# Weight tables in TensorE's matmuls: rows 1,184 words apart that begin 28 words into their tiles

## The chip, the cores and the metric

The kernel runs on one core of one Trainium2 chip. What counts is the device time of one execution in microseconds (us), as the median of several runs. Before the change it is 536.01 us (three runs, 535.65 to 536.07).

## What is computed

Two adapter layers with residuals, on 64 sequences of 64 tokens of 1,024 features in float32, 4,096 rows in all. Cut to what matters:

```python
# layer 0: a rank-16 adapter per sequence
x = x + einsum('bnr,bor->bno', einsum('bni,bri->bnr', x, B[ids]), A[ids])
# layer 1: a dense matrix, and a mixture of 8 rank-16 adapters, the two best weighted per token
base   = einsum('btd,od->bto', x, W)              # 1024 x 1024
logits = einsum('btd,ed->bte', x, Wr) + 5 * onehot(language)
gates  = top-2 softmax of logits, 0 elsewhere     # 8 per token
h      = einsum('btd,erd->bter', x, A1)           # 8 x 16 = 128 per token
x = x + base + 2 * einsum('bter,bte,eor->bto', h, gates, B1)
```

Nearly all the work is the product of x after layer 0 with 1,160 columns: 128 of A1, 8 of Wr, and 1,024 of W.

## The kernel before

The rows are cut into 32 tiles of 128 (T = 32). The 1,024 features are contracted in C = 8 chunks of 128. The right-hand side of layer 1 lies in SBUF for the whole run as two tables, `w_hi` and `w_lo`, each of 128 partitions x 8 chunks x NW = 1,160 words of 4 bytes: columns 0 to 127 are A1, 128 to 135 are Wr, 136 (NH) to 1,159 are W with the identity added for the residual. `w_hi` holds the values rounded to the matmul's format fp32r, `w_lo` the rest, and x after layer 0 is split into `x1_hi` and `x1_lo` in the same way. Three products, hi by hi, hi by lo and lo by hi, give nearly full precision. The adapters B1 of the second layer lie in `lb_hi` and `lb_lo`, 1,024 words per partition.

A PSUM bank takes 512 columns, so the 1,160 columns are done in three parts (`PARTS`): 0 to 511, 512 to 835, 836 to 1,159, that is 512, 324 and 324 columns in the banks `O[0]` to `O[2]`. One part is 8 chunks x 3 products = 24 matmuls; a chunk of x is the stationary operand, a row piece of a table, `w[:, c, lo:hi]`, is the moving one. This is `make_part`, line 466; for the first tile, `first_part`, line 455, does the same 72 matmuls between the transposes that fill the tables. `add_lora`, line 479, adds three matmuls per part with the gated adapter values (`gt_hi`, `gt_lo`) against `lb_hi`, `lb_lo`: 376 columns for part 0, where only W's columns get them, and 324 for the other two.

The order on each engine is written out by hand, with waits on semaphores. Per tile n from 1 on, TensorE does: for every second n the small products `make_bx` of layer 0 for two later tiles (line 367); part 0; `add_l0` (line 385) for tile n + 1; part 1's matmuls 0 to 17; a transpose of the gated values (line 355); the rest of part 1; part 2's matmuls 0 to 11; `add_lora` of parts 0 and 1; part 2's matmuls 12 to 23; `add_lora` of part 2. VectorE chooses and weighs the experts, splits x and transposes; ScalarE rounds, and copies the finished parts out of PSUM (`out_part`, line 638); GpSimd issues the gathers of layer 0's adapters; SyncE issues the loads of x and the stores.

In the prologue the tables are filled block by block: TensorE transposes 128 rows of W, ScalarE writes `w_hi` from PSUM (`w_hi_part`, line 567), and VectorE or ScalarE writes `w_lo` (`w_lo_part`).

The lines that the change touches:

```python
    REST = (NW - BANK) // 2
    PARTS = [(0, BANK), (BANK, BANK + REST), (BANK + REST, NW)]
...
        w_hi = sb("w_hi", [P, C, NW], F32R)
        lb_hi = sb("lb_hi", [P, D], F32R)
...
                    mm = pe.matmul(O[part][:, 0:hi - lo], xs[:, n % 2, c, :], w[:, c, lo:hi],
                                   start=(k == 0), stop=(k == K3 - 1), skip_group_check=True)
```

Of the kernel before, what the change touches and what calls it, by code (L numbers as in the profile page):

```python
# [6 lines left out]
F32R = mybir.dt.float32r  # L7
# [5 lines left out]
P = 128  # L13
LANG_BIAS = 5.0
BANK = 512
SQ = 32
# [3 lines left out]
def two_adapter_layers(nc, x, adapter_ids, lang_ids, l0_A, l0_B, l1_W, l1_Wr, l1_A, l1_B, out):  # L20
    NB, S, D = x.shape
# [4 lines left out]
    BR = BPT * R  # L26
    C = D // P
    CB = BANK // P
    HB = C // CB
    F = D // NQ  # L30
    ER = E * R
    NH = ER + E
    NW = NH + D
    REST = (NW - BANK) // 2
    PARTS = [(0, BANK), (BANK, BANK + REST), (BANK + REST, NW)]
    NP = len(PARTS)
    K3 = 3 * C
    Q = P // 2
    NWB = D // P
    G = P // SQ  # L40
    assert ER == P and BR == SQ and HB == 2 and REST % 2 == 0 and F == SQ * C and D == SQ * SQ


    x_rows = x.rearrange("b s d -> (b s) d")
# [9 lines left out]
    with ExitStack() as ctx:  # L54
        def sb(name, shape, dt=F32):
            return ctx.enter_context(nc.sbuf_tensor(name, shape, dt))
# [4 lines left out]
        def sem(name):  # L61
            return ctx.enter_context(nc.semaphore(name))

        w_hi = sb("w_hi", [P, C, NW], F32R)
        w_lo = sb("w_lo", [P, C, NW], F32R)
        lb_hi = sb("lb_hi", [P, D], F32R)
        lb_lo = sb("lb_lo", [P, D], F32R)
        ident = sb("ident", [P, P])
        minus_ident = sb("minus_ident", [P, P], F32R)
        expert_no = sb("expert_no", [P, E])  # L70
# [900 lines left out]
```

## Time and profile before

| | |
|---|---|
| median of three runs | 536.01 us (535.65 to 536.07) |
| the profiled execution | 535.63 us |
| its span, first to last instruction | 533.8 us |
| TensorE busy | 522.1 us (98%), 3,500 matmuls |
| VectorE, ScalarE, GpSimd busy | 325.5, 210.7, 173.5 us (61, 39, 32%) |
| mean granted clock of TensorE | 0.997 |
| DMA | 60.42 MB, 113 GB/s over the span |

The page is of one profiled execution. A busy share counts the time in which at least one instruction of the engine is under way. Matmuls are pipelined: a matmul's recorded duration runs on while the next ones have begun, so the time that one costs in a row of them is the distance between two starts. The loop over tiles 1 to 31 begins some 43 us into the span.

### The profile page before, as it was taken

Reading aid. Unit: us, or ns where it says so; the run is one execution under the profiler, and the core shown is the slowest. Engines: PE = TensorE matmul, PEld = TensorE weight load, DVE = VectorE, ACT = ScalarE, POOL = GpSimd, SP = SyncE. Lnnn points to the kernel's source line nnn. Section 1 sums busy time; section 2 is a strip of 40 time slices with the busy share of each in tenths; the row PEclk is TensorE's granted clock in tenths of the full one; section 3 lists DMA queues with packets and bytes.
Section 4 is the critical chain, followed back from the end, with each engine's and each line's share of the span. In section 5 each row is a group of like instructions: output and inputs, shape, how many; then the busy total and the mean of one; then the engine's idle time right before and its main releaser. Section 6 shows DMA issues by size and latency. Waiting matters only on the chain.

```text
span 533.8 us, 9378 instructions
## 1 busy us (share of the span) xinstructions
PE 522.1 (98%) x3500; PEld 477.6 (89%) x3500; DVE 325.5 (61%) x829; ACT 210.7 (39%) x493; POOL 173.5 (32%) x162
## 2 busy tenths in 40 slices
PE   6899999999999999999999999999999999999997
PEld 5788899998999999899999989999898999989897
DVE  4888676755567665556765555686555668555321
ACT  4646433425344242524424353442435344343311
POOL 6462322334322343432134342323433222341100
PEclk9999999999999999999999999999999999999999
DMA  8933523444332344333244433324443333421101
GB/s 333 319 100 107 147 89 90 124 129 129 92 117 85 95 128 129 125 94 110 69 120 128 129 112 96 101 79 129 128 126 107 96 100 89 129 88 41 41 40 41
DMA packets 30865, 60.42 MB, mean 113 GB/s; under 512 B 4316, under 2 KB 20060, under 8 KB 30820
## 3 DMA queue, kind: packets, MB, share of 16 engines
q1 hardware_dynamic: 24144, 38.81, 24.1%
q0 software_dynamic: 6656, 20.98, 13.8%
q8 instruction: 28, 0.46, 0.4%
q14 instruction: 17, 0.14, 0.1%
q10 hardware_dynamic: 20, 0.03, 0.0%
HBM read 43.02 MB, written 16.78 MB: 112 GB/s over the span
## 4 chain that ended last, share of the span: by engine, by line
PE 87%; DVE 8%; DMA 2%; ACT 2%; issue 1%; ACTq 0%; DVEq 0%
PE o_bank L466 71%; PE o_bank L479 8%; PE x_bank L385 4%; PE b_bank L367 3%; DVE a_raw L743 1%; DMA b_in<-in_L_cond_B_dram,b_run 1%; DVE x_bank L725 1%; DVE w_lo L700 1%; DVE x_lo L700 1%; PE b_bank L355 1%; ACT bx_pair L614 1%; DMA ids<-in_itok_B_dram 0%; DVE b_raw L736 0%; PE o_bank L455 0%; DVE top_no L803 0%
## 5 line engine op out<-in xcount | busy, mean ns | idle before, releaser
L466 PE MATMUL o_bank<-w_hi,x_hi 128*128 128x512 f32 (+1 forms) x744 | 258.0, 347 | 0.0
L466 PE MATMUL o_bank<-w_hi,x_lo 128*128 128x512 f32 (+1 forms) x744 | 252.5, 339 | 0.0
L466 PE MATMUL o_bank<-w_lo,x_hi 128*128 128x512 f32 (+1 forms) x744 | 251.8, 338 | 0.0
L296 POOL TENSOR_TENSOR a_t<-a_raw,a_t 64x1024 fp32r<-64x1024 f32 x30 | 72.0, 2399 | 283.8 <-ACT a_t L587 283.8
L466 PEld LDWEIGHTS o_bank<-w_hi,x_hi 128*128 128x128 f32 x744 | 140.2, 188 | 12.7 <-issue 3.0
L466 PEld LDWEIGHTS o_bank<-w_hi,x_lo 128*128 128x128 f32 x744 | 139.9, 188 | 10.9
L466 PEld LDWEIGHTS o_bank<-w_lo,x_hi 128*128 128x128 f32 x744 | 140.2, 188 | 10.0
L596 ACT COPY xt<-x_bank 128x512 f32<-128x512 f32 x64 | 37.6, 588 | 122.0 <-DVE x_bank L725 118.9
L725 DVE STREAM_TRANSPOSE x_bank<-x_in 128x512 f32<-128x512 f32 x60 | 67.4, 1168 | 0.0
L271 POOL DMA_INDIRECT a_in<-in_L_cond_A_dram,a_run x64 | 60.9, 951 | 19.2 <-issue 19.2
L743 DVE STREAM_TRANSPOSE a_raw<-a_in 128x1024 f32<-128x1024 f32 x32 | 64.1, 2002 | 0.0
L638 ACT COPY out_sb<-o_bank 128x324 f32<-128x324 f32 (+1 forms) x96 | 39.7, 452 | 59.1 <-PE o_bank L479 59.1
L796 DVE SCALAR_TENSOR_TENSOR logit<-is_lang,o_bank 128x8 f32<-128x8 f32 x32 | 5.1, 160 | 89.5 <-PE o_bank L466 89.5
L629 ACT ACTIVATE expd<-top 128x1 f32<-128x1 f32 x32 | 9.4, 295 | 96.7 <-DVE top L799 96.7
L614 ACT COPY bx_pair<-bx_half 32x128 f32<-32x128 f32 x120 | 35.6, 297 | 23.7 <-DVE bx_half L763 21.5
L700 DVE TENSOR_TENSOR x_lo<-x_bank,x_hi 128x512 fp32r<-128x512 f32 x64 | 40.9, 680 | 0.7 <-ACT x_hi L621 0.7
L277 POOL DMA_INDIRECT b_in<-in_L_cond_B_dram,b_run x32 | 31.9, 997 | 22.6 <-DVE a_t L700 11.8
L385 PEld LDWEIGHTS x_bank<-bx_t,a_t 128*128 128x128 f32 x256 | 33.4, 191 | 2.9 <-issue 0.4
L621 ACT CAST x_hi<-x_bank 128x512 fp32r<-128x512 f32 x64 | 33.8, 579 | 4.2 <-PE x_bank L385 4.2
L771 DVE TENSOR_TENSOR bx_all<-bx_half,bx_pair 128x128 f32<-128x128 f32 x30 | 9.5, 318 | 41.9 <-ACT bx_pair L614 41.9
L587 ACT CAST a_t<-a_raw 128x1024 fp32r<-128x1024 f32 x32 | 33.6, 1048 | 3.0 <-DVE a_raw L743 3.0
L763 DVE TENSOR_TENSOR bx_half<-b_bank,bx_swap 128x128 f32<-128x128 f32 x30 | 8.6, 286 | 40.6 <-ACT bx_swap L607 40.6
(102 smaller groups left out, 483.4 us busy)
## 6 DMA issues: line engine op xcount, KB each, us to landing
out_dram<-out_sb SPq DMA_DIRECT2D x31, 512.0 KB, 2.9
x_in<-in_x_dram SPq DMA_DIRECT2D x120, 128.0 KB, 3.7
w_in<-in_L_cond_W_dram SPq DMA_DIRECT2D x6, 512.0 KB, 8.5
x_in<-in_x_dram SPq DMA_DIRECT2D x2, 512.0 KB, 3.2
out_sb<-in_L_cond_W_dram SPq DMA_DIRECT2D x2, 512.0 KB, 14.6
a_in<-in_L_cond_A_dram,a_run POOLq DMA_INDIRECT x64, 3.5
w_in<-in_L_cond_A_dram SPq DMA_DIRECT2D x1, 512.0 KB, 4.6
b_in<-in_L_cond_B_dram,b_run POOLq DMA_INDIRECT x32, 2.9
```

The lines of the kernel that those rows point to most:

```text
L271: pool.indirect_dma_start(a_in[:, m % 2, b, :], None, l0_A_runs, bass.IndirectOffsetOnAxis(ap=a_run[:, m * BPT + b:m * BPT + b + 1], axis= ...
L296: nc.gpsimd.tensor_tensor(lower, a_raw[Q:P, :], lower.bitcast(F32), ALU.subtract).then_inc(a_lo_ready, 1)
L385: mm = pe.matmul(X[m % 2][h][:, c * P:(c + 1) * P], a_t[:, d:d + P], bx_t[:, m % 2, :], start=False, stop=True, skip_group_check=True)
L466: mm = pe.matmul(O[part][:, 0:hi - lo], xs[:, n % 2, c, :], w[:, c, lo:hi], start=(k == 0), stop=(k == K3 - 1), skip_group_check=True)
L479: mm = pe.matmul(O[part][:, skip:hi - lo], gt[:, :], lb[:, lo + skip - NH:hi - NH], start=False, stop=(k == 2), skip_group_check=True)
L596: nc.scalar.copy(xt[:, m % 2, chunks(h), :], bank_chunks(X[m % 2][h])).then_inc(xt_ready, 1)
L614: nc.scalar.copy(bx_pair[q * SQ:(q + 1) * SQ, :], bx_half[o * SQ:(o + 1) * SQ, :]).then_inc(pair_ready, 1)
L621: nc.scalar.copy(x1_hi[:, m % 2, chunks(h), :], bank_chunks(X[m % 2][h])).then_inc(x1_hi_ready, 1)
L638: nc.scalar.copy(out_sb[:, n % 2, lo + skip - NH:hi - NH], O[part][:, skip:hi - lo]).then_inc(out_ready[part], 1)
L700: return nc.vector.tensor_tensor(dst, raw, hi.bitcast(F32), ALU.subtract)
L725: nc.vector.transpose(X[m % 2][h][:, :].rearrange("p (k g i) -> p k g i", k=CB, i=SQ), src[:, chunks(h), :, :]).then_inc(xT_ready, 1)
L743: nc.vector.transpose(a_raw[:, :].rearrange("p (k i f) -> p f k i", k=C, i=SQ), a_in[:, m % 2, :, :].rearrange("p b (f r) -> p f b r", r=R ...
```

## The change

The tables get a row pitch of 1,184 words (37 x 32) in place of 1,160, and begin 28 words into their tiles. `REST` is rounded down to whole 32 words, so that the parts are columns 0 to 511, 512 to 831 and 832 to 1,159: 512, 320 and 328 wide. `lb_hi` and `lb_lo` begin 4 words into tiles that are 32 words longer. All that comes behind these tiles in SBUF moves by 2,048 bytes per partition.

```diff
-    REST = (NW - BANK) // 2
+    LINE = 32
+    SHIFT = 28
+    PITCH = (NW + LINE - 1) // LINE * LINE
+    REST = (NW - BANK) // 2 // LINE * LINE
     PARTS = [(0, BANK), (BANK, BANK + REST), (BANK + REST, NW)]
...
-    assert ER == P and BR == SQ and HB == 2 and REST % 2 == 0 and F == SQ * C and D == SQ * SQ
+    assert ER == P and BR == SQ and HB == 2 and F == SQ * C and D == SQ * SQ
...
-        w_hi = sb("w_hi", [P, C, NW], F32R)
-        w_lo = sb("w_lo", [P, C, NW], F32R)
-        lb_hi = sb("lb_hi", [P, D], F32R)
-        lb_lo = sb("lb_lo", [P, D], F32R)
+        w_hi = sb("w_hi", [P, SHIFT + C * PITCH], F32R)[:, SHIFT:].rearrange("p (c w) -> p c w", c=C)
+        w_lo = sb("w_lo", [P, SHIFT + C * PITCH], F32R)[:, SHIFT:].rearrange("p (c w) -> p c w", c=C)
+        lb_hi = sb("lb_hi", [P, LINE + D], F32R)[:, 4:4 + D]
+        lb_lo = sb("lb_lo", [P, LINE + D], F32R)[:, 4:4 + D]
```

The allocation lays `w_hi` at byte 16,512 of each partition and `w_lo` at 53,632 before and 54,528 after, all of them multiples of 128 bytes (32 words); so are the places of `lb_hi` and `lb_lo`. No engine's list of instructions changes its order or its waits. The word at which the moving operand begins, counted modulo 32, is:

| moving operand | before, chunks 0 to 7 | after |
|---|---|---|
| tables, part 0 | 0, 8, 16, 24, 0, 8, 16, 24 | 28 in all |
| tables, part 1 | 0, 8, 16, 24, 0, 8, 16, 24 | 28 in all |
| tables, part 2 | 4, 12, 20, 28, 4, 12, 20, 28 | 28 in all |
| l1_B, parts 0, 1, 2 | 0, 24, 28 | 4, 28, 28 |

## Rows read from the trace of the kernel before

**Rows 1.** The page: busy us, share and instructions per engine; clock; chain.

```profile
PE 522.1 (98%) x3500; PEld 477.6 (89%) x3500; DVE 325.5 (61%) x829; ACT 210.7 (39%) x493; POOL 173.5 (32%) x162
...
PEclk9999999999999999999999999999999999999999
...
PE 87%; DVE 8%; DMA 2%; ACT 2%; issue 1%; ACTq 0%; DVEq 0%
```

**Rows 2.** The page: chain by line, groups of line 466; its stretch (us, busy, PEclk, DMA).

```profile
PE o_bank L466 71%; PE o_bank L479 8%; PE x_bank L385 4%; PE b_bank L367 3%; DVE a_raw L743 1%; DMA b_in<-in_L_cond_B_dram,b_run 1%; DVE x_bank L725 1%; DVE w_lo L700 1%; DVE x_lo L700 1%; PE b_bank L355 1%; ACT bx_pair L614 1%; DMA ids<-in_itok_B_dram 0%; DVE b_raw L736 0%; PE o_bank L455 0%; DVE top_no L803 0%
...
L466 PE MATMUL o_bank<-w_hi,x_hi 128*128 128x512 f32 (+1 forms) x744 | 258.0, 347 | 0.0
...
43.50:533.80 490.30, 415.39 (x2232) 360.45 (x2232) 1.00 0.36 103
```

**Rows 3.** Who waited for whom, TensorE: us in total, times, longest.

```profile
PE o_bank L418 <- DVE idsf L846: 3.2, 1, 3.2
PE x_bank L355 <- POOL w_in L306: 1.6, 1, 1.6
PE x_bank L355 <- DVE w_lo L700: 1.3, 1, 1.3
...
PE x_bank L432 <- ACT w_hi L567: 0.3, 1, 0.3
```

**Rows 4.** Timeline, part 0: start us, us; first matmuls of chunks 1, 4, 5, 7.

```profile
313.47 0.40 PE L466 MATMUL o_bank<-w_hi,x_hi 128*128 128x512 f32 x1
...
315.57 0.40 PE L466 MATMUL o_bank<-w_hi,x_hi 128*128 128x512 f32 x1
...
316.27 0.39 PE L466 MATMUL o_bank<-w_hi,x_hi 128*128 128x512 f32 x1
...
317.66 0.40 PE L466 MATMUL o_bank<-w_hi,x_hi 128*128 128x512 f32 x1
```

**Rows 5.** Timeline, part 1 of the tile before: first matmuls of chunks 1 and 5.

```profile
303.40 0.31 PE L466 MATMUL o_bank<-w_hi,x_hi 128*128 128x324 f32 x1
...
305.18 0.31 PE L466 MATMUL o_bank<-w_hi,x_hi 128*128 128x324 f32 x1
```

**Rows 6.** Timeline, part 2, same tile: chunks 0, 3, line 479; chunks 4, 7, line 479.

```profile
306.62 0.31 PE L466 MATMUL o_bank<-w_hi,x_hi 128*128 128x324 f32 x1
...
307.95 0.31 PE L466 MATMUL o_bank<-w_hi,x_hi 128*128 128x324 f32 x1
...
308.40 0.33 PE L479 MATMUL o_bank<-lb_hi,gt_hi 128*128 128x376 f32 x1
...
309.35 0.31 PE L466 MATMUL o_bank<-w_hi,x_hi 128*128 128x324 f32 x1
...
310.69 0.31 PE L466 MATMUL o_bank<-w_hi,x_hi 128*128 128x324 f32 x1
...
311.12 0.31 PE L479 MATMUL o_bank<-lb_hi,gt_hi 128*128 128x324 f32 x1
```

**Rows 7.** Line 466, durations ns min/median/max: chunks 0-2, 3, 4-6, 7 of part 2.

```profile
L466 PE MATMUL o_bank<-w_hi,x_hi x3: 311/312/313, 306.6 to 307.5; 128*128 128x324 f32 x3
...
L466 PE MATMUL o_bank<-w_hi,x_hi x1: 308/308/308, 308.0 to 308.0; 128*128 128x324 f32 x1
...
L466 PE MATMUL o_bank<-w_hi,x_hi x3: 311/312/313, 309.4 to 310.2; 128*128 128x324 f32 x3
...
L466 PE MATMUL o_bank<-w_hi,x_hi x1: 306/306/306, 310.7 to 310.7; 128*128 128x324 f32 x1
```

**Rows 8.** Timeline, line 479: part 1's first and third, part 2's third.

```profile
308.91 0.31 PE L479 MATMUL o_bank<-lb_hi,gt_hi 128*128 128x324 f32 x1
...
309.21 0.31 PE L479 MATMUL o_bank<-lb_hi,gt_lo 128*128 128x324 f32 x1
...
311.43 0.31 PE L479 MATMUL o_bank<-lb_hi,gt_lo 128*128 128x324 f32 x1
```

## The prediction

> **What bounds the kernel now.** I read the page's busy shares, clock and chain first. TensorE is busy for 98% of the span at a granted clock shown as 9 tenths or more in every slice, and 1.00 over the stretch of line 466, which is the 2.4 GHz level; the chain that ended last lies on TensorE for 87% of the span, with 71% on line 466 and 8% on line 479 alone [rows 1, 2]. Then the list of who waited for whom, for TensorE alone: its longest wait is 3.2 us for the id row in the prologue, and the next are 1.6 and 1.3 us [rows 3]. No wait in the loop over tiles is of that size. So a tile lasts as long as its matmuls take to stream, and the question is what one matmul costs.
>
> A matmul's recorded duration overlaps the next one, so the cost is the distance from start to start. In the timeline, chunks 1 to 6 of a part 0, three matmuls of 512 columns each, go from 313.47 to 317.66 us: 4.19 us for 18, 0.233 us for one [rows 4]. Chunks 1 to 4 of a part 1, 12 matmuls of 324 columns, go from 303.40 to 305.18: 0.148 us for one [rows 5]. Between the two widths lie 188 columns and 85 ns: 0.452 ns per column, and what does not depend on the width is 148 - 324 x 0.452 = 1.5 ns. At 2.4 GHz a column would take 1/2.4 = 0.417 ns; the rows thus lose some 8% against the granted clock. Line 466 has 744 matmuls of each of three kinds [rows 2], 72 per tile in 31 tiles, and line 455 does the same 72 for the first tile, so there are 2,304.
>
> **The change part by part.** (1) *Widths.* Parts 1 and 2 go from 324 and 324 columns to 320 and 328. By the slope a matmul of part 1 gets 1.8 ns shorter and one of part 2 1.8 ns longer; with 24 of each per tile the sum is 0. The same holds for the l1_B matmuls of line 479, three of each part per tile, and for ScalarE's copies out, which are off the chain: the page's chain gives ScalarE 2%. At the very end the last part is 4 columns wider in the matmuls, the copy and the last store: 12 matmuls of k = 12 to 23 by 1.8 ns, that is 0.02 us, which I leave out. (2) *No instruction is moved.* Each engine's list, with its waits, is the same row for row but for these widths, so no queue is passed and no wait is added. (3) *The writes into the tables.* ScalarE and VectorE write the tables in the prologue, with another row step and start; the same elements in the same number of runs. I cost that at nothing: TensorE's own waits for w_lo and w_hi there are 1.3 and 0.3 us [rows 3], and a few per cent of these are under 0.1 us either way. (4) *Where a moving operand begins.* This is the term that counts. Call phase the word in a run of 32 words (128 bytes) at which a matmul's first column lies. Both table tiles lie on whole runs, before and after. Before, chunk c begins at phase 8c in parts 0 and 1 (0, 8, 16, 24, and again) and at 4 + 8c in part 2 (4, 12, 20, 28, and again). After, rows are 37 x 32 words apart and 28 in, and 512 and 832 are whole runs too, so all 72 matmuls begin at phase 28. l1_B begins at 0, 24 and 28 before and at 4, 28 and 28 after.
>
> So the trace of before already holds every multiple of 4 as a phase, and phase 28 in the two chunks c = 3 and c = 7 of part 2. At 512 columns the phases 8, 16 and 24 (chunks 1 to 3) take 2.10 us, 0.70 per three matmuls, phase 0 (chunk 4) takes 0.70, and phases 8 and 16 (chunks 5 and 6) 1.39, 0.695 per three [rows 4]. At 324 columns phases 8, 16, 24 and 0 take 1.78 us, 0.445 per three [rows 5]. In part 2, phases 4, 12 and 20 take 1.33 us and the second time 1.34; phase 28 takes 308.40 - 307.95 = 0.45 and the second time 311.12 - 310.69 = 0.43 [rows 6]. The mean of the two at phase 28 is 0.440, that of the ten other chunks (1.78 + 1.33 + 1.34) / 10 = 0.445: 5 ns per three, 1.7 ns per matmul. The timeline has two decimals, so I look at the same tile's durations in ns, the first matmul of each chunk: 311 to 313 with a median of 312 at phases 4, 12 and 20, in both halves, but 308 and 306 at phase 28 [rows 7]. That is 5 ns less on one matmul of three, 1.7 ns per matmul of the three, if the other two gain nothing. The two readings agree. Against them stand the l1_B matmuls: from the first to the third start part 1, at phase 24, needs 308.91 to 309.21, 0.30 us, and part 2, at phase 28, 311.12 to 311.43, 0.31 us [rows 6, 8]. There phase 28 gains nothing.
>
> I take 1.6 ns, a little under both, per matmul that comes to phase 28 anew, and carry it over to 512 columns and to the new widths unscaled, since no row shows phase 28 there. New to it are 24 matmuls of part 0, 24 of part 1 and 18 of part 2 per tile, 66 x 32 tiles = 2,112. The sum is 2,112 x 1.6 ns = 3.4 us. The bounds: nothing at all, and the best single reading, 0.43 against 0.445, 5 ns per matmul, 10.6 us; below nothing the rows of line 479 put it, if 0.31 against 0.30 over two steps holds for all: 5 ns more each, 10.6 us the other way. Nothing hides a gain on TensorE for long: VectorE is busy 61% of the span and ScalarE 39% [rows 1], so they can follow a tile that is 0.1 us shorter.
>
> The profiled execution lasted 535.63 us around a span of 533.8. Less 3.4 us that is 532.2; the median of three runs, 536.01, stands 0.38 higher, so I forecast 532.6 us.
>
> **The rivals.** *A: the phase does not count, 536.0 us.* The other seven phases lie within 0.443 and 0.447 us per three at 324 columns [rows 5, 6], the 512-column rows show no trend, and the l1_B rows contradict the gain; the widths add up to 0. It may also be that c = 3 and 7 are short because 28 + 324 = 11 x 32, so that they *end* with a run; after the change nothing does, and the 6 matmuls per tile lose their 1.6 ns, 0.3 us in all, still no change. The Trainium skill speaks for this rival: its page "SBUF — State Buffer", section "Door 1: The DMA port swizzle", says that memory lines there are 16 bytes long and that full bandwidth wants at least two hits in each; all starts and widths here are whole lines of 16 bytes before and after, with four words each, and by that rule the time would stay. The rows of 0.443 to 0.447 us agree with it, the two at phase 28 by half.
>
> *B: the forecast, 532.6 us*, between 529 and 535.
>
> *C: slower, by the half piece at each end, 541.5 us.* Suppose the operand is fetched in pieces of 8 words and each piece touched costs its full 8 x 0.452 = 3.6 ns. Before, 512 columns touch 64 pieces, and 324 touch 41 whether they begin at a multiple of 8 or 4 behind one, so no row can show it. After, phase 28 lies 4 behind: 512 columns touch 65, 320 touch 41, 328 touch 42. That is one piece more for 48 matmuls per tile, 1,536 x 3.6 ns = 5.5 us. It decides as soon as a half piece is not shared with the matmul before. Pieces of 16 or 32 words are excluded by the rows of part 0: phase 0 would save one of 33 or 17 there, 7 or 14 ns per matmul, and three at phase 0 take 0.70 us like the others [rows 4].
>
> *D: much faster, 507 us.* If the 8% that rows lose against the granted clock came from changing phases between matmuls, one phase for all would give it back: 233 - 213 = 20 ns for 512 columns and 148 - 135 = 13 ns for 324, so 24 x 20 + 48 x 13 = 1.1 us per tile; less the 1.5 to 4 ns that do not depend on the width this is some 0.9 us, by 32 tiles 29 us. Against it: the three matmuls of one chunk share one phase already, two of their three steps lie inside the chunk, and three still take 0.70 us [rows 4]. The Trainium skill has that spacing as a rule, the page "TensorE: Matmul & The Clock Gate", section "Back-to-back issue gap": width over 2.4 GHz and 2.5 ns, 216 ns for 512 columns. The trace disagrees, with 233 ns [rows 4].
>
> **How the numbers follow.** Chances: B 0.47, A 0.29, C 0.14, D 0.06, something else that is slower 0.04. B is the likeliest, so 532.6 us is predicted. The range leaves out D, C at its full price and the last four in a hundred, some 0.2 in all: 528.5 to 538.5 us, from B with 3.6 ns per matmul to a C with 0.45 of its price. Faster by over 0.2%, about what a measurement of this kernel can tell from no change (1.1 us), is B without its last sliver and D: 0.52. Within it: 0.30. Slower: 0.18.
>
> **What would show it.** In the profile after, three matmuls of any chunk should start 0.435 us after one another at 320 columns, some 0.445 at 328, and 0.69 or 0.695 at 512; A would show 0.44, 0.45 and 0.70, C 0.44, 0.46 and 0.71. TensorE's waits in the loop should stay absent, the clock row the same. The spread of durations within one form should shrink, since all rows share a phase. The prediction is wrong if the two short chunks owe their time to their place at the end of a run of matmuls, to the end of their columns, or to the 324 columns, and not to where they begin.

## The result, and the profile after

The changed kernel takes 534.65 us (median of 11 runs, 533.95 to 535.24) against 536.29 us before (11 runs): a ratio of 0.997 with an interval of 0.9961 to 0.9978. Measured again beside other kernels it was 534.86 against 535.72 us, 0.9981 [0.9972, 0.999]. It is 0.2 to 0.3% faster; the forecast was 0.64%. The direction held, the size did not.

The page of the changed kernel, in the order of [rows 1, 2]: busy time, granted clock, the chain by engine and by line.

```profile
span 532.3 us, 9378 instructions
...
PE 521.4 (98%) x3500; PEld 478.2 (90%) x3500; DVE 326.7 (61%) x829; ACT 210.6 (40%) x493; POOL 173.1 (33%) x162
...
PEclk9899999999999999999999999999999999999999
...
PE 88%; DVE 7%; ACT 2%; issue 1%; POOL 1%; DMA 0%; ACTq 0%; DVEq 0%
```

TensorE is the bound as before, and the granted clock of the loop is the same (the one 8 in the row is a slice of the prologue), so the matmuls' spacing has to tell where 1.5 us of span went. First the groups of line 469, which was 466, by form: busy us, mean ns of one.

```profile
L469 PE MATMUL o_bank<-w_hi,x_hi 128*128 128x512 f32 x248 | 98.6, 398 | 0.0
L469 PE MATMUL o_bank<-w_lo,x_hi 128*128 128x512 f32 x248 | 96.9, 391 | 0.0
L469 PE MATMUL o_bank<-w_hi,x_lo 128*128 128x512 f32 x248 | 96.9, 391 | 0.0
```

And the same groups of the kernel before, which stood there only with both forms together [rows 2]:

```profile
L466 PE MATMUL o_bank<-w_hi,x_hi 128*128 128x512 f32 x248 | 99.6, 402 | 0.0
L466 PE MATMUL o_bank<-w_hi,x_lo 128*128 128x512 f32 x248 | 98.2, 396 | 0.0
L466 PE MATMUL o_bank<-w_lo,x_hi 128*128 128x512 f32 x248 | 97.6, 393 | 0.0
```

The 512-column matmuls got 2 to 5 ns shorter in recorded duration. The timeline of one tile gives the spacing: part 0, first matmuls of chunks 1 and 7; part 1, chunks 1 and 5; part 2, chunks 0, 3 and line 482, then chunks 4, 7 and line 482.

```profile
296.69 0.40 PE L469 MATMUL o_bank<-w_hi,x_hi 128*128 128x512 f32 x1
...
300.82 0.39 PE L469 MATMUL o_bank<-w_hi,x_hi 128*128 128x512 f32 x1
...
302.83 0.31 PE L469 MATMUL o_bank<-w_hi,x_hi 128*128 128x320 f32 x1
...
304.59 0.31 PE L469 MATMUL o_bank<-w_hi,x_hi 128*128 128x320 f32 x1
...
306.02 0.31 PE L469 MATMUL o_bank<-w_hi,x_hi 128*128 128x328 f32 x1
...
307.38 0.31 PE L469 MATMUL o_bank<-w_hi,x_hi 128*128 128x328 f32 x1
...
307.82 0.33 PE L482 MATMUL o_bank<-lb_hi,gt_hi 128*128 128x376 f32 x1
...
308.77 0.31 PE L469 MATMUL o_bank<-w_hi,x_hi 128*128 128x328 f32 x1
...
310.12 0.32 PE L469 MATMUL o_bank<-w_hi,x_hi 128*128 128x328 f32 x1
...
310.58 0.31 PE L482 MATMUL o_bank<-lb_hi,gt_hi 128*128 128x328 f32 x1
```

Part 0: 4.13 us for 18 matmuls in place of 4.19 [rows 4]. Part 1: 1.76 us for 12 in place of 1.78 [rows 5], but they are 4 columns narrower. Part 2: chunks 0 to 2 in 1.36 us in place of 1.33, chunks 4 to 6 in 1.35 in place of 1.34; of the two chunks that were at phase 28 before, chunk 3 takes 0.44 in place of 0.45 and chunk 7 0.46 in place of 0.43 [rows 6]. Part 2 is 4 columns wider.

To follow this over all tiles, the starts in the trace, in ns, are subtracted over each stretch of a tile and averaged over the 31 tiles of the loop (over 30 for the parts behind part 0, since the last tile has no `add_l0`). "Loop" runs from 0.26 us ahead of the first part-0 matmul of tile 1 to the end of the last matmul, in every run alike, so that its differences count. From TensorE's first matmul to the loop it took 40.1 to 41.4 us, without regard to the edits (the same code took 40.4 and 41.1), so kernels with one run are compared by their loops. The loop of one and the same code differs too, by up to 0.6 us (484.05 to 484.66 us in three runs below), so a smaller difference between two single runs shows nothing.

| us | part 0 per tile | parts 1, 2 and line 479/482 per tile | loop |
|---|---|---|---|
| before | 5.633 | 8.779 | 487.06 |
| changed | 5.551 | 8.822 | 485.82 |
| difference | -0.082 | +0.043 | -1.24 |

So part 0 gained 82 ns per tile, 2.5 us in 31 tiles, and the rest of the tile gave half of it back.

### The profile page after: what moved, and what is told of

Its sections match the earlier page's. It is cut to its first block, busy times and chain, and to the rows that moved or that the text cites. A ratio compares the mean times of both kernels' runs of the same rounds, so it can differ in the third digit from the quotient of the medians.

```text
span 532.3 us, 9378 instructions
## 1 busy us (share of the span) xinstructions
PE 521.4 (98%) x3500; PEld 478.2 (90%) x3500; DVE 326.7 (61%) x829; ACT 210.6 (40%) x493; POOL 173.1 (33%) x162
## 4 chain that ended last, share of the span: by engine, by line
PE 88%; DVE 7%; ACT 2%; issue 1%; POOL 1%; DMA 0%; ACTq 0%; DVEq 0%
PE o_bank L469 70%; PE o_bank L482 8%; PE x_bank L388 4%; PE b_bank L370 3%; DVE a_raw L746 1%; DVE x_bank L728 1%; PE b_bank L358 1%; DVE w_lo L703 1%; DVE x_lo L703 1%; ACT bx_pair L617 1%; DMA ids<-in_itok_B_dram 0%; PE o_bank L458 0%; PE o_bank L358 0%; DVE top_no L806 0%; POOL a_in L274 0%
## 5 line engine op out<-in xcount | busy, mean ns | idle before, releaser
L728 DVE STREAM_TRANSPOSE x_bank<-x_in 128x512 f32<-128x512 f32 x60 | 68.4, 1186 | 0.0
L641 ACT COPY out_sb<-o_bank 128x376 f32<-128x376 f32 (+2 forms) x96 | 39.6, 452 | 58.6 <-PE o_bank L482 58.6
```

The costliest lines, as they stand in the source:

```text
L641: nc.scalar.copy(out_sb[:, n % 2, lo + skip - NH:hi - NH], O[part][:, skip:hi - lo]).then_inc(out_ready[part], 1)
L728: nc.vector.transpose(X[m % 2][h][:, :].rearrange("p (k g i) -> p k g i", k=CB, i=SQ), src[:, chunks(h), :, :]).then_inc(xT_ready, 1)
```

## The experiments

**First: is it the start, the pitch or the widths?**

`e1_shift0`:

```diff
-    SHIFT = 28
+    SHIFT = 0
```

> The changed kernel with the tables at the start of their tiles: pitch 1,184 and widths 512, 320, 328 stay, all 72 matmuls begin at phase 0, the l1_B tables stay 4 words in. After, a 512-column matmul took 0.228 us (three in 0.685), one of 320 0.1465, one of 328 0.1506; before 0.2325 at 512. Theory S (the start at phase 28 is what counts): 512 goes back to about 0.233 us, the run to about 536 us or above. Theory R (equal phase of one row to the next is what counts, whatever it is): 512 stays at 0.228, 320 and 328 stay, the run at 534.6 us.

Measured: 538.33 us against 535.78 for before on the same chip; part 0 5.676 us per tile, loop 489.04, slower than before by 2.0 us. Its timeline, part 0, first matmuls of chunks 1 and 7:

```profile
299.26 0.40 PE L469 MATMUL o_bank<-w_hi,x_hi 128*128 128x512 f32 x1
...
303.48 0.40 PE L469 MATMUL o_bank<-w_hi,x_hi 128*128 128x512 f32 x1
```

4.22 us for 18 matmuls, 0.2344 us each, against 4.13 at phase 28. Theory R, that any one phase for all rows does it, falls: the same pitch and the same widths 28 words earlier are the slowest kernel of all.

`e2_shift16`:

```diff
-    SHIFT = 28
+    SHIFT = 16
...
-        w_hi = sb("w_hi", [P, SHIFT + C * PITCH], F32R)[:, SHIFT:].rearrange("p (c w) -> p c w", c=C)
+        w_hi = sb("w_hi", [P, LINE + C * PITCH], F32R)[:, SHIFT:].rearrange("p (c w) -> p c w", c=C)
```

> The same with all 72 matmuls at phase 16 (both tables 16 words into tiles that are whole runs of 32 words). Theory S: 512 columns at 0.231 to 0.233 us, between phases 0 and 28 at best. Theory R: 0.228 as in the changed kernel, 534.6 us. Theory W (the distance to the phase of the stationary chunk of x, which is 24, counts: 28 is 4 behind it): neither 0 (8 behind) nor 16 (24 behind) gives 0.228, and the two differ from each other.

The kernel was not what was meant: the longer tile made its rows 1,186 words apart, so that chunks 0 to 7 begin at phases 16, 18 and so on to 30. Measured: 537.20 us against 535.78; part 0 5.613, loop 487.99. As a test of phase 16 it says nothing; as a mixture of the upper half it lies between before and after in part 0.

`e3_pitch1160`:

```diff
-    PITCH = (NW + LINE - 1) // LINE * LINE
-    REST = (NW - BANK) // 2 // LINE * LINE
+    PITCH = NW
+    REST = (NW - BANK) // 2
```

> The changed kernel with the old pitch and widths: rows 1,160 words apart, parts 512, 324, 324, tables 28 words in. Chunks of parts 0 and 1 begin at 28, 4, 12, 20 and again, those of part 2 at 0, 8, 16, 24. Theory S: only chunks 0 and 4 of parts 0 and 1 are short (0.685 us per three at 512 columns), the rest 0.695 to 0.70; the run some 0.6 us under the one before. Theory R: all chunks as before, 0.6975 on average, 536.2 us.

Measured: 535.04 us; part 0 5.599 us, loop 485.75, as short as the changed kernel's although only chunks 0 and 4 of parts 0 and 1 begin at 28. Part 1 of its timeline, first matmuls of chunks 3, 4 and 5, at phases 20, 28 and 4:

```profile
304.55 0.31 PE L469 MATMUL o_bank<-w_hi,x_hi 128*128 128x324 f32 x1
...
305.00 0.30 PE L469 MATMUL o_bank<-w_hi,x_hi 128*128 128x324 f32 x1
...
305.43 0.31 PE L469 MATMUL o_bank<-w_hi,x_hi 128*128 128x324 f32 x1
```

The chunk at 28 takes 0.43 us, the one ahead of it 0.45. In a mixture of phases, then, 28 is short again at 324 columns, in another chunk, part and place than in [rows 6]. That reading was real; what it was worth comes below. At 512 columns the same run does not show it: chunk 4, at phase 28, takes 230.7 ns per matmul, and chunk 5 behind it, at phase 4, 229.3 (medians over the tiles). So theory S, that only chunks 0 and 4 are short, does not hold there either.

`e4_pitch1188`:

```diff
-    PITCH = (NW + LINE - 1) // LINE * LINE
+    PITCH = (NW + LINE - 1) // LINE * LINE + 4
```

> The changed kernel with rows 1,188 words apart: widths 512, 320, 328 stay, and chunks 0 to 7 begin at 28, 0, 4, 8, 12, 16, 20, 24 in every part. It holds every phase at each width. Theory S: chunk 0 alone is short; 512 columns average 0.232 us over the other chunks. Theory R: no chunk is short, 0.2325 throughout at 512, and the run is near 536.3 us or above. Theory N (the widths alone made the change): 320 at 0.1465, 328 at 0.1506 in every chunk.

Measured: 537.14 us; part 0 5.643 us per tile, loop 487.77, 0.7 us above before. With the new widths and mixed phases nothing is gained, so the widths alone did not make the change (theory N falls).

**Second: which phases, and is it the moving operand's own?**

`e7_shift24`, `e8_shift12` and `g4_shift20` put all 72 matmuls at phase 24, 12 or 20, with pitch and widths as changed:

```diff
-    SHIFT = 28
+    SHIFT = 24
```

> The changed kernel with all 72 matmuls at phase 24. Phase 0 throughout took 0.2344 us at 512 columns, 28 took 0.2284. Theory S1 (28 alone is good, by lying 4 words ahead of a run of 32): 0.231 to 0.234 at 24, the run at 536 us or above. Theory S2 (the later in the run the start, the better, a smooth slope): 0.229 to 0.230, the run at 535 us.

> The same at phase 12, which is 4 words ahead of a run of 16. If runs of 16 words count and not of 32 (theory S16), 512 columns take 0.228 us as at 28, and the run is at 534.6 us; if runs of 32 count (theory S1), 0.231 to 0.234 and the run above 536 us.

> The changed kernel with all 72 matmuls at phase 20, widths 512, 320, 328. At 512 columns phase 0 took 0.2344 us, 12 0.2335, 24 0.2298, 28 0.2286. Theory S2 (a smooth slope along the run): 0.231 to 0.232, loop about 486.6 us. Theory S1 (a step): 0.2335 as at 12.

Measured, with the undisturbed chunks of part 0 (chunks 1 to 7, the median over the tiles of each; one tile more or less moves such a figure by up to 0.3 ns, and over all 31 tiles phase 28 has 228.9):

| phase of all matmuls | 0 | 12 | 20 | 24 | 28 | mixed, before |
|---|---|---|---|---|---|---|
| ns per 512-column matmul | 234.4 | 233.5 | 230.1 | 229.8 | 228.6 | 232.1 |
| part 0, us per tile | 5.676 | 5.654 | 5.589 | 5.582 | 5.551 | 5.633 |
| loop, us | 489.04 | 487.99 | 484.88 | 485.69 | 485.82 | 487.06 |
| one execution, us | 538.33 | 536.91 | 533.92 | 534.02 | | |

Beside these runs, one execution of before took 535.78 us (phase 0) and 536.34 (12 and 24), and its median was 536.29 (20). At 512 columns a start late in a run of 32 words is cheap, an early one dear, with 12 on the dear side: runs of 16 are excluded, as S16 falls. Between 20 and 24 the table shows no difference. But the loop does not follow part 0: phase 20 has 38 ns more in part 0 than 28, and a shorter loop (484.90 us when run again, below).

`e5_x1_moved` moves the stationary operand:

```diff
+        sb("gap", [P, 8])
         x1_hi = sb("x1_hi", [P, 2, C, P], F32R)
```

> The changed kernel with 8 unused words ahead of the x tables, so that the stationary chunks begin at phase 0 in place of 24, and everything behind them in SBUF 8 words later; the tables stay at phase 28. Theory W (the distance between moving and stationary phases counts): 512 columns leave 0.228 us and go to 0.231 to 0.234. Theory S (the moving operand's own start counts): 0.228 us, loop and run as in the changed kernel, 534.6 us.

Measured: 533.99 us; 512 columns 230.0 ns, part 0 5.581 us, parts 1 and 2 8.754, loop 484.63. Theory W in its plain form falls, since 230.0 is nearer to 228.6 than to 233; theory S does not hold exactly either. Part 0 gets 0.5% longer and parts 1 and 2 0.8% shorter. The edit moves all that lies behind the x tables as well, the gated values `gt_hi` and `gt_lo` among it, and it was run once; that the place of the stationary chunks does it is likely, but not shown by itself.

**Third: the widths.** `e6_parts324` (one run), `g1_parts324_timed` and `h2_parts324_again` are one kernel; `h1_changed_again` is the changed kernel beside it on the same chip.

```diff
-    REST = (NW - BANK) // 2 // LINE * LINE
+    REST = (NW - BANK) // 2
```

> The changed kernel with the old widths 512, 324, 324: pitch 1,184, parts 0 and 1 at phase 28, part 2 at phase 0 in every chunk. Theory S with the gain on 512 columns alone: part 0 5.55 us per tile as in the changed kernel, parts 1 and 2 together some 0.02 us shorter per tile than with 320 and 328 (324 took 0.146 to 0.148 us, 320 and 328 together 0.2972 against 2 x 0.148 = 0.296), so about 0.7 us less than the changed kernel in the run, 533.9 us. If the widths were part of the gain: 534.6 us or more.

> The kernel of the run with parts of 512, 324 and 324, pitch 1,184, tables at 28, timed against the kernel before. Its one execution lasted 533.8 us, its loop over tiles 484.66 us against 485.82 of the changed kernel and 487.06 of before. If the widths 320 and 328 cost time, as those loops say, the ratio to before is 0.9955 to 0.996, under the changed kernel's 0.997; if the difference was only one run's scatter, 0.997.

> The changed kernel itself, beside the next three on one chip. Its first measurement was 0.997 of before [0.9961, 0.9978], 534.65 us, loop 485.82. Expected again: 0.9965 to 0.9975; the theories of the other three are read against this one.

> Pitch 1,184 and 28 words in, but parts of 512, 324 and 324. Theory: the widths 320 and 328 cost 37 ns per tile, 1.2 us (loops 484.66 and 484.32 against 485.82), so this kernel is 0.9945 to 0.996 and 1.0 to 1.5 us under the changed one. Rival: the widths cost nothing and the earlier 0.9956 was scatter, so both are equal within 0.5 us.

| | ratio to before | interval | median us | part 0 | rest of tile | loop |
|---|---|---|---|---|---|---|
| e6 | one run | | 533.80 | 5.555 | 8.783 | 484.66 |
| g1 | 0.9956 | 0.994 to 0.9973 | 533.59 | 5.554 | 8.772 | 484.32 |
| h1 | 0.9981 | 0.9972 to 0.999 | 534.86 | 5.552 | 8.820 | 485.79 |
| h2 | 0.9946 | 0.9933 to 0.996 | 532.90 | 5.554 | 8.762 | 484.05 |

On one chip, h2 is 1.96 us under h1, and the intervals are apart. In this order of the matmuls the widths 320 and 328 cost time; k1 and k2 below have the same two layouts with one transpose moved, and do not differ. By form, h2's groups:

```profile
L469 PE MATMUL o_bank<-w_hi,x_hi 128*128 128x324 f32 x496 | 158.2, 319 | 0.0
L469 PE MATMUL o_bank<-w_lo,x_hi 128*128 128x324 f32 x496 | 153.9, 310 | 0.0
L469 PE MATMUL o_bank<-w_hi,x_lo 128*128 128x324 f32 x496 | 153.6, 310 | 0.0
L469 PE MATMUL o_bank<-w_hi,x_hi 128*128 128x512 f32 x248 | 98.6, 397 | 0.0
```

The 512-column group is as in the changed kernel; with 324 columns, part 1 at phase 28 takes 148.6 ns per matmul and part 2 at phase 0 146.75, 295.35 together, where the changed kernel's 146.6 and 150.7 make 297.3. So 324 columns at phase 28 in every chunk are no shorter than the 148.2 of part 1 before.

The 146.75 is not a price of 324 columns at phase 0, though. e6, g1, h2 and k2 below have the same part 2 in the same places, and its first 12 matmuls take 1.76 us in some tiles and 1.79 in others, its last 12 likewise 1.76 or 1.79 to 1.80, with nothing between. Of the first 30 tiles of the loop, the first half is long in 23 (e6), 19 (g1), 5 (h2) and 16 (k2), the second half in 7, 3, 2 and 15. So the same matmuls have two spacings, 2 to 3 ns apart, that neither their start nor their width decides; part of what looks like a price of the narrow widths is how many tiles fell on which. In the changed kernel the first 12 take 1.80 or 1.81 us and the last 12 always 1.81.

**Fourth: do the gains add?** `g2_parts324_x1_moved` is that kernel with the stationary operand moved, and `h3_shift20_parts324` the same with phase 20; `h4_shift20_again` is phase 20 with the new widths.

```diff
-    REST = (NW - BANK) // 2 // LINE * LINE
+    REST = (NW - BANK) // 2
...
+        sb("gap", [P, 8])
```

> The same with the stationary chunks moved from phase 24 to 0. In the run that moved them alone 512 columns went from 0.2286 to 0.2300 us, 320 from 0.1466 to 0.1455 and 328 from 0.1507 to 0.1485: loop 484.63. If these add to the widths: part 0 +0.03 us per tile, parts 1 and 2 -0.05 to -0.07, loop 483.5 to 484.2, ratio 0.994 to 0.995. If 324 columns gain nothing from the move: loop 485.7, ratio 0.997.

> Parts of 512, 324 and 324, with the tables 20 words in, so parts 0 and 1 at phase 20 and part 2 at 24. If phase and widths add: part 0 5.59 us per tile as at phase 20, parts 1 and 2 as at 28 or better (320 took 0.1451 at 20 against 0.1466 at 28), so 0.994 to 0.996. If they don't add, as the move of the stationary chunks and the widths did not (loop 487.54): 0.998 or above.

> Widths 512, 320, 328 with all matmuls at phase 20. Its one execution lasted 533.92 us. Theory L (any place late in the run of 32 does, 512 gains 2.4 ns at 20 and 4 at 28, and the other widths decide the rest): ratio 0.995 to 0.9965, a little under the changed kernel. Theory S1 (28 is the place): slower than the changed kernel by 0.5 us or more.

| | ratio to before | interval | part 0 | rest of tile | loop |
|---|---|---|---|---|---|
| g2 | 1.0003 | 0.9993 to 1.0013 | 5.609 | 8.817 | 487.54 |
| h3 | 0.9979 | 0.997 to 0.9988 | 5.611 | 8.749 | 485.56 |
| h4 | 0.9969 | 0.9957 to 0.9981 | 5.589 | 8.753 | 484.90 |

They don't add. Moving the stationary operand alone, or going back to 324 alone, each shortened the loop by 1.2 us or more; both together lengthen it by 1.7. At phase 20 the widths of 324 lengthen the loop by 0.7 us where they shortened it by 1.2 to 1.8 at 28; the intervals of h3 and h4 overlap.

**Fifth: a wait that came with the change.** After part 1's first 18 matmuls TensorE transposes the gated values that VectorE has just made. In the changed kernel's timeline, TensorE and then VectorE, in a tile in which VectorE had layer 0's small products (`bx_t`) to do first:

```profile
321.11 0.31 PE L469 MATMUL o_bank<-w_hi,x_lo 128*128 128x320 f32 x1
321.26 0.33 PE L358 MATMUL b_bank<-ident,gated 128*128 128x128 f32 x1
321.34 0.40 PE L469 MATMUL o_bank<-w_hi,x_hi 128*128 128x320 f32 x1
```

```profile
317.81 0.29 DVE L774 TENSOR_TENSOR bx_all<-bx_half,bx_pair 128x128 f32<-128x128 f32 x1 [1.40 <-ACT bx_pair L617]
...
318.73 0.35 DVE L781 SCALAR_TENSOR_TENSOR bx_t<-bx_hi,minus_odd,bx_own 128x128 fp32r<-128x128 f32 x1
319.00 0.15 DVE L799 SCALAR_TENSOR_TENSOR logit<-is_lang,o_bank 128x8 f32<-128x8 f32 x1
...
320.91 0.29 DVE L826 TENSOR_TENSOR gated<-o_bank,gate 128x128 f32<-128x128 f32 x1
```

And in the kernel before, such a tile:

```profile
321.46 0.29 DVE L823 TENSOR_TENSOR gated<-o_bank,gate 128x128 f32<-128x128 f32 x1
```

```profile
321.92 0.27 PE L355 MATMUL b_bank<-ident,gated 128*128 128x128 f32 x1
```

In the changed kernel VectorE's product ends at 321.20, the transpose starts at 321.26 and takes 80 ns of TensorE's line; before, the product ends at 321.75 and the transpose starts 0.17 us behind it. In the tile between it starts at 305.04 and the next at 305.06. From the trace's starts that stretch, beyond the first two tiles, is 83 to 87 ns in 13 tiles and 25 to 28 ns in the others; before it was 25 to 30 in all of these.

Counted from the first matmul of `make_bx`, VectorE's product ends at 10.08 us in the tiles behind it, before and after alike (medians of the trace's times): the steps from `bx_all` to `gated` follow each other without a wait, whenever part 0 ends. The transpose came at 10.26 us before and at 10.14 now, 0.09 us sooner by part 0 and 0.03 by part 1's first 18 matmuls.

`g3_gated_later` was to test it:

```diff
-                make_part(n, 1, 0, 18)
+                make_part(n, 1, 0, 20)
                 turn_gated(n)
-                make_part(n, 1, 18, K3)
+                make_part(n, 1, 20, K3)
```

> The same, and the transpose of the gated values stands behind 20 of part 1's matmuls in place of 18. In the changed kernel that transpose takes 80 ns in place of 26 in every second tile, since VectorE's product ends just ahead of it, 15 tiles by 54 ns = 0.8 us; with 324 columns 11 ns, 0.2 us. If that is a wait for VectorE, it goes: 26 to 28 ns in every tile, 0.2 to 0.7 us less than the kernel without this edit. If it is not, the 80 ns move along.

Measured: ratio 1.0001 [0.9991, 1.001], loop 487.09 against 487.54 of g2. It could not tell: g2 turned out slow, and had 25 to 28 ns in every tile already. So the edit was made again on the changed kernel and on the one with parts of 324.

> The changed kernel with the transpose of the gated values behind 20 of part 1's matmuls in place of 18, 0.29 us later. If it waits for VectorE: 26 to 28 ns in every tile in place of 84 in every second, 13 x 58 ns = 0.75 us less in the loop, 485.05 in place of 485.8, ratio 0.9965 to 0.997 where the changed kernel had 0.997 and 0.9981. If the 84 ns are no wait: loop 485.8.

> Parts of 512, 324, 324 with the same edit. If a wait: 13 x 27 ns = 0.35 us less than 484.05 to 484.3 in the loop, ratio 0.9935 to 0.9955 where it had 0.9946 and 0.9956. If no wait: the loop stays.

| | ratio to before | interval | median us | that stretch, ns | loop |
|---|---|---|---|---|---|
| k1 | 0.9952 | 0.9939 to 0.9966 | 533.33 | 25 to 27 | 484.65 |
| k2 | 0.9954 | 0.9941 to 0.9968 | 533.47 | 25 to 29 | 484.48 |

The transpose's group, and its start in tile 1, in the changed kernel and then in k1 (us busy, mean ns, idle):

```profile
L358 PE MATMUL b_bank<-ident,gated 128*128 128x128 f32 x32 | 9.5, 298 | 1.1 <-DVE gated L826 1.1
...
53.98 0.33 PE L358 MATMUL b_bank<-ident,gated 128*128 128x128 f32 x1 [0.87 <-DVE gated L826]
```

```profile
L358 PE MATMUL b_bank<-ident,gated 128*128 128x128 f32 x32 | 8.8, 274 | 0.7 <-DVE gated L826 0.7
...
53.70 0.33 PE L358 MATMUL b_bank<-ident,gated 128*128 128x128 f32 x1 [0.54 <-DVE gated L826]
```

Two matmuls later, the wait is gone and the loop is 1.17 us shorter. 13 x 58 ns = 0.75 us of that is the wait. Another 0.33 us is tile 1, the first of the loop, where the transpose waits for VectorE in every kernel: with two more matmuls ahead of it the wait is 0.54 us in place of 0.87. The remaining 0.1 us is not explained. On the kernel with parts of 324, where the stretch took 54 ns in most of those tiles, the edit gave nothing: 484.48 against 484.05 and 484.32. The waits are gone there too, but part 2's long spacing stands in 16 and 15 tiles where h2 had 5 and 2. And k1 and k2, on one chip, have medians of 533.33 and 533.47 us: with the transpose two matmuls later, 320 and 328 cost nothing against 324 that could be read. The best versions are g1, h2, k1 and k2, 0.9946 to 0.9956 of before in their own runs; their intervals overlap, and none is shown to be best.

## Why the prediction was right in direction and wrong in size

*The bound* was right: TensorE is busy for 98%, its spacing sets the time, and the one wait found in the loop that came with the change is that for VectorE.

*"The widths' sum is 0"* held in one pair of kernels and not in another. The slope of 0.452 ns per column says 2 x 148 ns for both pairs. At one pitch and shift, h1 against h2, 320 with 328 take 297.3 ns and 324 with 324 take 295.35; the whole rest of the tile is 58 ns longer, some 14 of them the wait, 1.7 us in the loop and 1.96 us in the medians. With the transpose later, k1 against k2, the loops are 0.17 us apart and the medians 0.14 the other way. Between the two pairs the wait differs, which is gone in k1 and k2, and how many tiles had the long spacing of part 2; the slope knows neither.

*"1.6 ns per matmul that comes to phase 28, unscaled"* is the term that failed, and it was mis-sized in both directions. At 512 columns it was too small: 232.1 to 228.6 ns, or 82 ns per tile where 24 x 1.6 = 38 stood in the sum. At the narrow widths it was too large: 42 matmuls x 1.6 = 67 ns per tile stood there, and 320 columns take 146.6 ns where the slope without any gain gives 146.4, and 328 take 150.7 for 150.0. The reason lies in how the price was read. Phase 28 was short in [rows 6, 7] in chunks whose neighbours began elsewhere, and it was short again in e3, in another chunk. But with every chunk at 28 (h2's part 1) 324 columns take 148.6 ns, no less than before. The price of one odd row among others was not the price of all rows being like it. That the wide matmuls gained at 28 is no merit of the price, which came from rows of 324 columns alone; there the forecast's direction was luck. The rows of line 479, which spoke against the gain, and the step "carry it over unscaled, since no row shows phase 28 there" were the warning.

*"Nothing hides a gain for long"* was wrong in one place. VectorE is free 39% of the time, but in every second tile it comes straight from layer 0's small products to the gating steps, and it did not follow when part 0 got shorter: its product ends 10.08 us behind the start of `make_bx` before and after. The transpose came to it 0.12 us sooner, 0.09 by part 0 and 0.03 by part 1's first 18 matmuls (2.694 to 2.698 us in place of 2.724 to 2.727), and that used up its slack. It cost 13 x 58 ns = 0.75 us, which the stretch gives back in k1.

*The rivals.* A, no effect of the start, is excluded by e1 against the changed kernel: 28 words at one pitch and one set of widths are 3.2 us of loop. The rule cited for it, of whole 16-byte lines (the Trainium skill, "SBUF — State Buffer", section "Door 1: The DMA port swizzle"), cannot tell these kernels apart, as all begin on whole lines; the trace has 234.4 against 228.6 ns between them, so something beside that rule counts. C, a piece of 8 words lost at 512 columns, would have made them 3.6 ns longer; they are 3.5 shorter. D is excluded as well: 228.6 ns is far from the 213 of the granted clock. The 216 ns cited for it stand in that section of the Trainium skill ("TensorE: Matmul & The Clock Gate", "Back-to-back issue gap") for a single matmul; the shortest spacing of 512 columns here is 228.6 ns. The sum then reads: part 0 -82 ns, parts 1 and 2 without the wait +19, the wait +24, together -39 ns per tile, 31 x 39 = 1.2 us.

What stays open is why a late start in the run of 32 words is cheaper at 512 columns, why moving the x tables shifts it, and what decides which of two spacings the narrow parts take, so that the +19 ns are measured but not explained. The gains do not add, so no rule for the next layout follows from these runs.

## What to carry to other kernels

Where a kernel is bound by back-to-back matmuls, the word at which the moving operand begins is worth trying: one number changed the loop by 3.2 us of 489 here, with the same instructions. Try it on the whole kernel and measure widths and shift apart, for gains in single rows of a mixed layout did not carry over, and two edits that each helped were slower together. When a stretch on the bound engine gets shorter, look for the wait whose margin it used up: here 0.12 us was enough. And before a price is put on a row, see whether the same row has one length in all tiles and in a second run.

## What the runs showed of the hardware that was not expected

- 512 fp32r columns take 234.4 ns from start to start at phase 0, 233.5 at 12, 230.1 at 20, 229.8 at 24 and 228.6 at 28, with the granted clock between 0.993 and 1.000 in all of these runs. The narrow widths do not follow: 320 columns take 147.5 ns at 0, 146.8 at 12, 145.2 at 20 and 146.6 at 28.
- Part 0 repeats: in three runs with one layout (e6, g1, h2) it took 5.555, 5.554 and 5.554 us per tile, and in the changed kernel's two 5.551 and 5.552, so a difference of 5 ns per tile can be read from one trace. The rest of the tile does not: 8.783, 8.772 and 8.762 us in the same three runs, since 12 matmuls of 324 columns at phase 0 take 1.76 us in some tiles and 1.79 in others.
- With the stationary operand, and all that lies behind it, 8 words further (one run), 512 columns went from 228.6 to 230.0 ns, 320 from 146.6 to 145.5 and 328 from 150.7 to 148.5.
